# A perceiver layer's way from cross-attention to x2: whole tiles against column halves

**Trace summary.** How to read it: one execution, slowest core, us unless ns; L and a number is a source line. 1 busy time by engine, 2 the same in 40 slices (tenths; PEclk the granted TensorE clock), 3 DMA queues, 4 the chain that set the end, 5 groups by cost and what they waited for, 6 DMA issues and landing times.

```text
span 196.3 us, 3858 instructions
## 1 busy us (share of the span) xinstructions
PE 187.9 (96%) x1221; PEld 143.3 (73%) x1221; DVE 126.2 (64%) x268; ACT 104.9 (53%) x215; POOL 82.3 (42%) x61
## 2 busy tenths in 40 slices
PE   7997999999999999999999988999999999999993
PEld 5975999999999999999999976774543644454451
DVE  2656997698778778777877678844563513453431
ACT  1586876786777767768767330267458521122210
POOL 2269998867878768887676022010000000000000
PEclk9999999999999999999999999999999999999999
DMA  5999957866775884984592599999999999853200
GB/s 149 261 367 356 323 159 249 271 214 211 224 231 167 269 273 123 341 238 140 161 232 63 166 360 393 350 384 362 383 366 371 302 335 288 195 137 85 56 0 27
DMA packets 24907, 47.01 MB, mean 239 GB/s; under 512 B 1600, under 2 KB 11968, under 8 KB 24896
## 3 DMA queue, kind: packets, MB, share of 16 engines
q1 hardware_dynamic: 23664, 43.52, 69.1%
q10 hardware_dynamic: 1232, 3.35, 6.8%
HBM read 46.73 MB, written 0.13 MB: 239 GB/s over the span
## 4 chain that ended last, share of the span: by engine, by line
PE 81%; DMA 7%; issue 5%; DVE 3%; SPq 1%; POOL 1%; ACT 1%; POOLq 0%; DVEq 0%
PE bank L638 15%; PE bank L400 10%; PE bank L652 7%; PE bank L441 6%; PE bank L445 6%; PE bank L443 6%; PE bank L413 5%; PE bank L417 5%; PE bank L415 5%; PE bank L426 5%; DMA raw<-in_ctx_dram 5%; PE bank L662 2%; PE bank L669 2%; PE bank L544 2%; DMA W_sb<-in_L_xattn_W_dram 1%
## 5 line engine op out<-in xcount | busy, mean ns | idle before, releaser
L923 POOL TENSOR_TENSOR c_lo<-raw,c_hi 128x1024 fp32r<-128x1024 f32 (+1 forms) x25 | 53.9, 2157 | 21.4 <-ACT c_hi L756 21.1
L1006 DVE TENSOR_TENSOR cT_lo<-bank,cT_hi 128x512 fp32r<-128x512 f32 (+1 forms) x50 | 31.6, 674 | 9.8 <-ACT cT_hi L748 8.8
L748 ACT ACTIVATE cT_hi<-bank 128x512 fp32r<-128x512 f32 (+1 forms) x48 | 25.6, 585 | 9.3 <-PE bank L400 9.3
L441 PE MATMUL bank<-c_hi,pT_hi 128*128 128x258 f32 x98 | 29.9, 305 | 0.0
L445 PE MATMUL bank<-c_hi,pT_lo 128*128 128x258 f32 x98 | 27.7, 283 | 0.0
L443 PE MATMUL bank<-c_lo,pT_hi 128*128 128x256 f32 x98 | 27.6, 281 | 0.0
L400 PE MATMUL bank<-tab,raw 128*128 128x128 f32 x196 | 25.6, 273 | 1.3 <-DMA raw<-in_ctx_dram 1.3
L918 POOL TENSOR_TENSOR c_hi<-raw,zero 128x512 fp32r<-128x512 f32 (+1 forms) x25 | 25.7, 1026 | 2.3 <-DMA raw<-in_ctx_dram 2.3
L400 PEld LDWEIGHTS bank<-tab,raw 128*128 128x128 f32 x196 | 22.0, 141 | 1.7 <-DMA raw<-in_ctx_dram 1.5
L763 ACT ACTIVATE pT_hi<-bank 128x512 fp32r<-128x512 f32 (+1 forms) x25 | 14.8, 590 | 15.0 <-PE bank L426 14.8
L413 PE MATMUL bank<-cT_hi,q_hi 128*128 128x512 f32 (+1 forms) x50 | 21.5, 430 | 0.3 <-DVE q_lo L1055 0.3
(11 more groups left out here) (162 smaller groups left out, 294.4 us busy)
## 6 DMA issues: line engine op xcount, KB each, us to landing
raw<-in_ctx_dram SPq DMA_DIRECT2D x24, 512.0 KB, 3.8
bias<-biases_dram ACTq DMA_DIRECT2D x10, 320.0 KB, 5.7
late_gu<-in_L_ffn_Wg_dram SPq DMA_DIRECT2D x3, 1024.0 KB, 10.8
late_gu<-in_L_ffn_Wu_dram SPq DMA_DIRECT2D x3, 1024.0 KB, 11.6
late_d<-in_L_ffn_Wd_dram SPq DMA_DIRECT2D x3, 1024.0 KB, 13.6
early_gu<-in_L_ffn_Wg_dram SPq DMA_DIRECT2D x4, 512.0 KB, 4.7
early_gu<-in_L_ffn_Wu_dram SPq DMA_DIRECT2D x4, 512.0 KB, 5.0
early_d<-in_L_ffn_Wd_dram SPq DMA_DIRECT2D x4, 512.0 KB, 4.9
```

The costliest lines, as they stand in the source:

```text
L441: nc.tensor.matmul(bank[6 + r][:, 0:D + 2], ph, c_hi[:, slot, t, :], start=(t == 0), stop=False)
L748: nc.scalar.activation(cT_hi[:, g % 2, h, 0:n], bank[h][:, 0:n], ACT.Copy).then_inc(cThi_rdy, 1)
L923: nc.gpsimd.tensor_tensor(c_lo[:, slot, 0:nt, :], raw[:, slot, 0:nt, :], c_hi[:, slot, 0:nt, 0:D].bitcast(fp32), ALU.subtract).then_inc(cl ...
L1006: nc.vector.tensor_tensor(cT_lo[:, g % 2, h, 0:n], bank[h][:, 0:n], cT_hi[:, g % 2, h, 0:n].bitcast(fp32), ALU.subtract).then_inc(cTlo_rdy, 1)
```

**Starting point.**

- median of 3 runs: 198.26 us
- the profiled execution: 198.39 us
- its span, first to last instruction: 196.30 us
- PE, DVE, ACT, POOL busy in the span: 187.9, 126.2, 104.9, 82.3 us
- mean granted TensorE clock: 0.999
- DMA moved: 47.01 MB

**Computes.**

```python
x = x + xattn(layernorm(x), ctx, W, b)        # softmax over 12544 keys, values = ctx
h = layernorm(x)                              # the x1 of the kernel
p = (h @ proj_w + proj_b).reshape(B, L, 3, D) # v, then one factor for each order
v = p[:, :, 0]
for stage in range(2):                        # convolution over time, by Fourier transform
    v = conv(v, filter_time[stage])[:, :L] * p[:, :, stage + 1]
x = x + v                                     # the x2 of the kernel
x = x + soft_moe(layernorm(x))                # 16 experts of 64 slots; slot embeddings are
                                              # layer-normed too, and set the logits
```

**Change tried.** It replaces x1 by y = l·x + O (that is l times x1) up to the projection: a layer norm doesn't depend on the scale of a row, apart from the epsilon, which gets the factor l²D². The centred xh is made as D·y − sum(y), with the sum from the accumulator of the step that makes y. xh, its transposes, v, the transforms, products, inverses and the last steps go by halves of 128 columns, each half with a bank and a count of its own. ACT copies xh's transposes, between its two spectra. The products of a half are two instructions over (cosine, sine) pairs of planes. 1/l and x1 are made between the two halves of the first convolution. The slot norms go to ACT, as scale and shift. The second projection still follows v's, now into bank 6; the third goes ahead of the first inverse rather than behind it. PE's slot transposes stay behind the last inverse. The dummy transposes around xh's are one instead of six.

```diff
+        y_sum, l_eps = negm[:, 0:1], alpha[:, 0:1]
+        se_shift, stat12 = spare[:, 0:PAIRS], spare[:, PAIRS:PAIRS + 12]
...
-        prod = sb("prod", [P, 4, D], fp32, conv)
+        prod = sb("prod", [P, 2, 2, 2, P], fp32, conv)
...
         def transpose_xh(pe, n):
...
+            else:
+                for k in range(DK):
+                    pe.wait_ge(xh_rdy, k + 2)
+                    nc.tensor.transpose(bank[XH_BANK[1][k]][:, 0:P], xh[:, k * P:(k + 1) * P], ident
+                                        ).then_inc(xhT_ps, 1)
...
@@ tensor
-            keep_busy(2)
+            keep_busy(1)
             transpose_xh(pe, 1)
-            keep_busy(4)
-            pe.wait_ge(xhT_rdy, 2)
             pe.wait_ge(ld_pw, 32)
+            for k in range(DK):
+                pe.wait_ge(xhT_rdy, k + 2)
+                for h in range(2):
+                    last = nc.tensor.matmul(bank[V_BANK[h]][:, 0:P], xhT[:, k, :], pw[:, k, cols(h)],
+                                            start=(k == 0), stop=(k == DK - 1))
+                    if k == DK - 1:
+                        last.then_inc(proj_ps, 1)
...
-            project(0, D, 2)
-            project(D, 2 * D, 3)
+            project(D, 2 * D, 6)
...
+                for h in range(2):
+                    pe.wait_ge(v_rdy, 2 * o + h + 1)
+                    for i, dft in enumerate((dft_c, dft_s)):
+                        last = nc.tensor.matmul(bank[FREQ_BANK[h]][:, cols(i)], dft, vbuf[:, o, cols(h)],
+                                                start=True, stop=True)
+                    last.then_inc(freq_ps, 1)
                 if o == 0:
                     project(2 * D, 3 * D, 7)
+                for h in range(2):
+                    for i, inv in enumerate((inv_s, inv_c)):
+                        pe.wait_ge(prod_rdy, 4 * o + 2 * h + i + 1)
+                        for j in range(2):
+                            last = nc.tensor.matmul(bank[CONV_BANK[h]][:, 0:P], inv, prod[:, h, i, j, :],
+                                                    start=(i == 0 and j == 0), stop=(i == 1 and j == 1))
+                    last.then_inc(conv_ps, 1)
+            for n in range(4):
+                transpose_slots(n)
+            keep_busy(6)
...
@@ scalar
-            for o in range(ORDER):
-                spectrum(o)
+            spectrum(0)
+            for k in range(DK):
+                act.wait_ge(xhT_ps, k + 2)
+                nc.scalar.activation(xhT[:, k, :], bank[XH_BANK[1][k]][:, 0:P], ACT.Copy).then_inc(xhT_rdy, 1)
+            spectrum(1)
+            act.wait_ge(shift_rdy, 1)
+            for j in range(PAIRS):
+                nc.scalar.activation(se[:, j, :], se[:, j, :], ACT.Identity, scale=se_rstd[:, j:j + 1],
+                                     bias=se_shift[:, j:j + 1]).then_inc(se_rdy, 1)
...
@@ vector
-            link(nc.vector.reciprocal(linv[:, :], O[:, D:D + 1]))
-            link(nc.vector.scalar_tensor_tensor(out=x1[:, :], in0=O[:, 0:D], scalar=linv[:, 0:1], in1=x_sb[:, :],
-                                                op0=ALU.mult, op1=ALU.add))
...
+            y, total = xn, O[:, D:D + 1]
+            link(nc.vector.scalar_tensor_tensor(out=y[:, :], in0=x_sb[:, :], scalar=total, in1=O[:, 0:D],
+                                                op0=ALU.mult, op1=ALU.add, accum_out=y_sum))
+            for h in range(2):
+                nc.vector.tensor_scalar(xh[:, cols(h)], y[:, cols(h)], float(D), y_sum, ALU.mult, ALU.subtract
+                                        ).then_inc(xh_rdy, 1)
+            link(nc.vector.tensor_scalar(l_eps, total, total, EPS * D * D, ALU.mult, ALU.mult))
+            dve.wait_ge(xh_rdy, 3)
+            mean_and_variance(xh[:, :])
+            nc.vector.tensor_tensor(mv[:, 1:2], mv[:, 1:2], l_eps, ALU.add).then_inc(var_rdy, 1)
             slot_variance()
...
+            for h in range(2):
+                dve.wait_ge(proj_ps, h + 1)
+                projected(vbuf[:, 0, cols(h)], V_BANK[h], h * P, P).then_inc(v_rdy, 1)
+            dve.wait_ge(proj_ps, 3)
+            link(projected(p_sb[:, D:2 * D], 6, D, D))
             for o in range(ORDER):
+                for h in range(2):
+                    dve.wait_ge(freq_ps, 2 * o + h + 1)
+                    for i in range(2):
+                        nc.vector.tensor_tensor(prod[:, h, i, :, :],
+                                                bank[FREQ_BANK[h]][:, 0:2 * P].rearrange("p (j d) -> p j d", j=2),
+                                                spec[:, o, i:i + 2, cols(h)], ALU.mult).then_inc(prod_rdy, 1)
                 if o == 0:
+                    dve.wait_ge(proj_ps, 4)
+                    link(projected(p_sb[:, 2 * D:3 * D], 7, 2 * D, D))
+                    slot_shift()
+                for h in range(2):
+                    dve.wait_ge(conv_ps, 2 * o + h + 1)
+                    if o + 1 < ORDER:
+                        nc.vector.tensor_tensor(vbuf[:, o + 1, cols(h)], bank[CONV_BANK[h]][:, 0:P],
+                                                p_sb[:, (o + 1) * D + h * P:(o + 1) * D + (h + 1) * P], ALU.mult
+                                                ).then_inc(v_rdy, 1)
+                        if h == 0:
+                            link(nc.vector.reciprocal(linv[:, :], total))
+                            link(nc.vector.tensor_scalar(x1[:, :], y[:, :], linv[:, 0:1], None, ALU.mult))
+                    else:
+                        link(nc.vector.tensor_tensor(xn[:, cols(h)], bank[CONV_BANK[h]][:, 0:P],
+                                                     p_sb[:, (o + 1) * D + h * P:(o + 1) * D + (h + 1) * P], ALU.mult))
+                        link(nc.vector.tensor_tensor(x2[:, cols(h)], x1[:, cols(h)], xn[:, cols(h)], ALU.add))
+                        link(nc.vector.bn_stats(stat12[:, 6 * h:6 * h + 6], x2[:, cols(h)]))
+            link(nc.vector.bn_aggr(mv[:, :], stat12))
```

More of the change, by code:

```diff
@@ L250, in load_down @@
                           ).then_inc(ld_wd[p % WSLOTS], 16)
-        XH_BANK = (4, 1)
+        XH_BANK = (4, (1, 3))
         Q_BANK = (3, 4)
         def transpose_xh(pe, n):
[L257 to L260, removed]
+            if n == 0:
+                pe.wait_ge(xh_rdy, 1)
+                for k in range(DK):
+                    last = nc.tensor.transpose(bank[XH_BANK[0]][:, k * P:(k + 1) * P], xh[:, k * P:(k + 1) * P], ident)
+                last.then_inc(xhT_ps, 1)
+            else:
[3 more added lines that the diff above has]
+                                        ).then_inc(xhT_ps, 1)
         block = st.enter_context(nc.Block())
@@ L350, in perceiver_kernel, with cols @@
         UP_BANK = (2, 0)
-        SE_BANK = (6, 3, 2, 6)
+        SE_BANK = (6, 4, 2, 6)
+        V_BANK, FREQ_BANK, CONV_BANK = (2, 0), (4, 1), (5, 3)
+        def cols(h):
+            return slice(h * P, (h + 1) * P)
         @block.tensor
@@ L503, in transpose_slots @@
                 k, half = n // 2, n % 2
-                pe.wait_ge(se_rdy, 2 + half)
+                pe.wait_ge(se_rdy, 4 * (half + 1))
                 if n == 3:
@@ L995, in slot_variance, with slot_shift @@
                 nc.vector.tensor_scalar(se_mv[:, :, 1], se_mv[:, :, 1], EPS, None, ALU.add).then_inc(var_rdy, 1)
[L997 to L1001, removed]
+            def slot_shift():
+                dve.wait_ge(rstd_rdy, 3)
+                nc.vector.scalar_tensor_tensor(out=se_shift, in0=se_mv[:, :, 0], scalar=-1.0, in1=se_rstd[:, :],
+                                               op0=ALU.mult, op1=ALU.mult).then_inc(shift_rdy, 1)
             def ctx_lo(loop, g, n):
@@ L1085, in _, with projected @@
+            link(nc.vector.tensor_scalar(l_eps, total, total, EPS * D * D, ALU.mult, ALU.mult))
+            dve.wait_ge(xh_rdy, 3)
+            mean_and_variance(xh[:, :])
+            nc.vector.tensor_tensor(mv[:, 1:2], mv[:, 1:2], l_eps, ALU.add).then_inc(var_rdy, 1)
             slot_variance()
-            def projected(dst, b, o):
-                return nc.vector.scalar_tensor_tensor(out=dst, in0=bank[b][:, 0:D], scalar=rstd[:, 0:1],
-                                                      in1=pb[:, o * D:(o + 1) * D], op0=ALU.mult, op1=ALU.add)
+            def projected(dst, b, lo, n):
+                return nc.vector.scalar_tensor_tensor(out=dst, in0=bank[b][:, 0:n], scalar=rstd[:, 0:1],
+                                                      in1=pb[:, lo:lo + n], op0=ALU.mult, op1=ALU.add)
@@ L1091, in _ @@
             dve.wait_ge(ld_pw, 32)
             dve.wait_ge(rstd_rdy, 2)
[L1093 to L1096, removed]
-            for o in range(ORDER):
[L1099 to L1102, removed]
-                if o == 0:
[L1104 to L1111, removed]
-                    link(projected(p_sb[:, 2 * D:3 * D], 7, 2))
-                else:
-                    link(nc.vector.tensor_tensor(xn[:, :], bank[5][:, 0:D], p_sb[:, (o + 1) * D:(o + 2) * D],
-                                                 ALU.mult))
```

21 lines of the change are left out of this document (2 added, 19 removed).

**Forecast.** Relay latency between engines, and in parts PE's own passes, bound the stretch. The parts sum to 2.35 us in the span, 198.39 to 196.04; averaged with the median, plus 0.1 for joints, 196.1, range 195.3 to 197.5.

**After the run.** The kernel now needs 1.1% less time.

The changed kernel takes 195.72 us in the median of four runs (195.52 to 195.87), the kernel before 198.05 in the same comparison: a ratio of 0.9886, 95% interval 0.9867 to 0.9906. The profiled execution took 195.87 us for a span of 193.8, so the time around the span is what it was.

What follows compares the result with a forecast made beforehand.

Steps and rivals of the forecast that it cites:

- y, with its sum: Head, on DVE straight from O: the step carrying the sum takes 0.56 and ends at 114.16.
- 1: first projection: After the head, on PE: starts at 115.31 against 116.36, 1.05 us gained.
- 2: first transform: Transform of v on PE, after the second projection: at 117.15 against 118.26, gain 1.08.
- 3: first inverse, bound by PE: First convolution: starts at 118.90 after the third projection, sixteen PE passes of 0.11 us.
- 3: v by halves: First convolution's output: halves arrive at 120.10 and 120.98, with 1/l and x1 fitting between them.
- 4: second inverse: Second convolution on PE: starts from 121.89 against 124.05, 2.15 us gained so far.
- 5: L1120's counterpart: Tail on DVE, after steps by halves and the aggregate: starts at 125.27 against 127.67, gain 2.40.
- 6: norms on ACT: Eight slot norms leave DVE: 0.56 each, one per 0.46 with overlap, running 120.10 to 123.9.
- 6: first logits: PE's start after ACT's seT copies and xnT's half: 127.65 against 130.00, leaving 2.35 us.
- slow sum: Rival, chance 0.12: y's sum streams at half rate, the head loses 0.27, gain 2.1, time 196.3.
- named exception: Rival behind the stretch, chance 0.14: pair 4's late bias load takes the gain back, 198.3; half the effect 197.2.
- Clock, ACT and halves: Rivals: clock falls (0.04), 199.0; ACT late (0.05), 196.7 to 198.1; halves don't overlap on DVE (0.05), 196.7.

Runs made afterwards that it cites:

- proj3_behind: The changed kernel with the third projection back behind the first inverse and its DVE step behind v's second half: 196.62 us, ratio 0.9920.
- norms_on_act: The kernel before with only the eight slot norms moved to ACT: 197.49 us, ratio 0.9994.
- proj3_bias_early: The changed kernel with the third projection behind the first inverse and later bias loads issued before the hidT-copy wait: 196.26 us, ratio 0.9905.

**Why the prediction was right, point by point.**

Times of the prediction are on the clock of the kernel before; those measured have 0.16 added, for O's last step.

| step | forecast | measured |
|---|---|---|
| y, with its sum | 0.56, to 114.16 | 0.49 to the end of the read, 114.09 |
| 1: first projection | 115.31 | 115.39 |
| 2: first transform | 117.15 | 117.22 |
| 3: first inverse, bound by PE | 118.90 | 118.98 |
| 3: v by halves | 120.10, 120.98 | 120.07, 121.04 |
| 4: second inverse | 121.89 | 121.93 |
| 4: tail begins, by halves | 123.09, 124.08 | 123.09, 124.07 |
| 5: L1120's counterpart | 125.27 | 125.29 |
| 6: norms on ACT | 120.10, 0.56 each | 119.99, 4.05 for eight |
| 6: first logits | 127.65 | 127.66 |

**Head.** Right within 0.1. The wait for ACT ahead of the first projection is 0.35, a little more than the 0.3 that the prediction allowed as the longest idle time. The slow sum did not come: L1111 reads x_sb and O, both fp32 in SBUF, accumulates, and takes 0.48, as L1077 did, with the read of the sum (0.08 at 113.85) overlapping its end. By the Trainium skill ("Vector Engine (DVE) Microarchitecture Reference", section "Points that are easy to get wrong") it would have streamed at half rate; the row shows no such thing, and the measurement decides.

**Convolution.** Right, and for the reason given. In the first convolution PE's passes bound it, and proj3_behind shows it from the other side. In the second they do not alone: from the transform's start to the inverse's 1.16 pass where unbroken passes take 0.89. v's second half was ready at 121.33 and the first product of this order at 121.83 (both with the 0.16), each later than PE could have used it. The forecast had both waits (v's second half last, for 121.32, then products from 121.42), and 1.23 for the same way. What I had in my prices and not in my mind is how much of this rests on the norms' move. As a statement about the kernel before, "today DVE puts two slot norms before its products" was incomplete; norms_on_act put the norms there at 0.70 and not at 0.45. And the account that whole tiles are what costs time is only part of it: of the 2.34, the head and the norms bring 1.53 with whole tiles behind them, the third projection's place 0.49, and the halves from v to x2, in that order of steps, 0.32.

**Tail.** 2.38 gained against 2.40.

**ACT.** The estimate between the rows of 128 and 512 columns held: one norm takes 0.588 where 0.56 was estimated, and eight in 4.05 us are 0.51 apiece, against 0.46 assumed. They start 0.1 sooner and end at 124.04 with the 0.16, where the seT copies wait for PE anyhow. The last step before the logits is ACT's xnT, as the "0.21 <-ACT xnT" at 127.50 says: ACT and DVE are still on a par.

**Behind.** Forecast as unchanged, 66.3 us to the end of the span; it is 63.66 to the last DVE step in both. The named exception was rightly placed on the bias loads, but on the wrong pair: pair 4 moved with its issue, to 166.54 with the 0.16, 0.35 sooner than the forecast 166.9, and its slack grew (hid ready at 168.79 for a transpose at 169.28), while pair 5 used up 1.3 us of slack.

**Clock, ACT and halves.** None of these rivals came about: the clock is 1.00 throughout the stretch, PE's first logits start at 127.66 and not past 128.2, and the halves of v and of the tail overlap PE's passes.

**The size.** In the profile the sum comes out at 2.34 against 2.35, and no step of the table is off by more than 0.11, so this is not errors that cancel. The time of 196.1 was 0.4 too high, within what executions differ by: it was reckoned from a profiled execution of 198.39, with a little put on for joints, while the before side's median in the comparison is 198.05. The difference of the medians, 2.33, is the forecast 2.35.

**What to carry to other kernels.**

Split a relay between two engines into halves only after the engine that hands over has been cleared of side work: here the split, with one projection moved ahead, gained 0.81 us or lost 0.24, by where eight unrelated steps stood. When the split works, the next bound is the other engine's own queue: here the place of one projection in it was worth 0.49 us and the halves 0.32. So vary the order of a queue apart from the split, in a run of its own. Before booking a gain, list what lies behind it with a fixed issue point and no slack, and compare profiles from a common event close to the change, not from the start of the span.

**What was not expected of the hardware.**

The start of one and the same step after identical code, DVE's last one on O, varied from 111.57 to 113.51 us over the profiled executions, nearly as much as the whole change is worth. And a load of two times 320 KB on its own queue took 6.9 us to the step that waits for it when the weights' traffic was thinning out (160 GB/s), and between 8.7 (proj3_bias_early, issued at 160.93) and 10.2 us where it was issued sooner (226 to 307 GB/s): the price of the earlier issue.
